# GpSimd's additions regrouped: two gathers, then four small additions, in every batch of a recommendation tower

## The edit

GpSimd's order becomes: two gathers, then two `x_half` additions, then two `x_fold` additions, each of the latter for one gather (16 columns out, where one of 32 served two gathers). The two folds come right behind the two halves that they read. Before an even gather k, gathers k-4 and k-3 must have landed; before an odd one nothing is waited for. The first batch has these additions too, and there VectorE reduces `x_fold`, and TensorE and VectorE wait for `x_halved` in place of the landings. There are 512 additions of each kind, in place of 448 and 224.

```diff
             def halve(k):
...
                 pool.wait_ge(gather_landed[k % IN_FLIGHT], (k // IN_FLIGHT + 1) * 16)
-                if k < FIRST_K:
-                    return
-                if k >= FIRST_K + GATHERS:
-                    pool.wait_ge(x_folded, (k - GATHERS - FIRST_K) // 2 + 1)
+                if k >= GATHERS:
+                    pool.wait_ge(x_folded, k - GATHERS + 1)
                 nc.gpsimd.tensor_tensor(x_half[:, t, f, :], at[:, 0:D // 2], at[:, D // 2:D], ALU.add).then_inc(x_halved, 1)
 
-            def fold(j):
-
-                G, t = divmod(j, TILES)
-                if 2 * j < FIRST_K:
-                    return
-                pool.wait_ge(x_halved, 2 * j + 2 - FIRST_K)
-                if t == 0:
+            def fold(k):
+                G, n = divmod(k, GATHERS)
+                t, f = divmod(n, 2)
+                pool.wait_ge(x_halved, k + 1)
+                if n == 0 and G >= GR:
                     pool.wait_ge(x_summed, G - GR + 1)
-                nc.gpsimd.tensor_tensor(x_fold[:, G % GR, t, :, :], x_half[:, t, :, 0:D // 4],
-                                        x_half[:, t, :, D // 4:D // 2], ALU.add).then_inc(x_folded, 1)
+                nc.gpsimd.tensor_tensor(x_fold[:, G % GR, t, f, :], x_half[:, t, f, 0:D // 4],
+                                        x_half[:, t, f, D // 4:D // 2], ALU.add).then_inc(x_folded, 1)
 
             for k in range(NQ * STAGES * GATHERS):
...
-                if k >= IN_FLIGHT:
+                if k >= IN_FLIGHT and k % 2 == 0:
                     halve(k - IN_FLIGHT)
-                if k > IN_FLIGHT and (k - IN_FLIGHT) % 2 == 0:
-                    fold((k - IN_FLIGHT) // 2 - 1)
+                    halve(k - IN_FLIGHT + 1)
+                    fold(k - IN_FLIGHT)
+                    fold(k - IN_FLIGHT + 1)
                 if n == 0 and G >= GR:
                     pool.wait_ge(tr_filled, place_of_stage(q - 1, a))
-                    if q == 1:
-                        pool.wait_ge(x_summed, G - GR + 1)
-                    else:
-                        pool.wait_ge(x_halved, (G - GR + 1) * GATHERS - FIRST_K)
+                    pool.wait_ge(x_halved, (G - GR + 1) * GATHERS)
...
             def sum_x(q, a, n):
                 G = q * STAGES + a
-                if q == 0:
-                    for landed in gather_landed:
-                        dve.wait_ge(landed, (G + n) * GATHERS // IN_FLIGHT * 16)
-                    nc.vector.tensor_reduce(z_nat[:, 0, :, 2 * a:2 * a + 2],
-                                            gathered[:, :, G % GR, :].rearrange("p t (f n) -> p t f n", n=D),
-                                            axis=AX.X, op=ALU.add).then_inc(x_summed, 1)
-                    return
-                dve.wait_ge(x_folded, (G + n - STAGES) * TILES)
+                dve.wait_ge(x_folded, (G + n) * GATHERS)
...
             def transpose(q, a):
                 G, n = q * STAGES + a, STAGES_AT_ONCE[q]
-                if q == 0:
-                    for landed in gather_landed:
-                        pe.wait_ge(landed, (G + n) * GATHERS // IN_FLIGHT * 16)
-                else:
-                    pe.wait_ge(x_halved, (G + n) * GATHERS - FIRST_K)
+                pe.wait_ge(x_halved, (G + n) * GATHERS)
```

More of the change, by code:

```diff
@@ L258, in dlrm_tower @@
         LAST = NQ - 1
-        FIRST_K = STAGES * GATHERS
         def place(what, q, n):
@@ L326, in _ @@
             for k in range(NQ * STAGES * GATHERS - IN_FLIGHT, NQ * STAGES * GATHERS, 2):
-                fold(k // 2 - 1)
                 halve(k)
                 halve(k + 1)
-            fold(NQ * STAGES * TILES - 1)
+                fold(k)
+                fold(k + 1)
         @block.sync
@@ L496, in turned_product @@
                 p, first = q * NS + STEP_OF[q]["turned", i], COLS * TURNED[c][0]
-                if t == 0 and q == 0:
-                    for landed in gather_landed:
-                        dve.wait_ge(landed, (first + COLS) * GATHERS // IN_FLIGHT * 16)
-                elif t == 0:
-                    dve.wait_ge(x_halved, (q * STAGES + first + COLS) * GATHERS - FIRST_K)
+                if t == 0:
+                    dve.wait_ge(x_halved, (q * STAGES + first + COLS) * GATHERS)
                 dve.wait_ge(step_done, p + 1)
```

## The program it belongs to

```python
e = jnp.stack([tbl_0[ids[:, 0]], ..., tbl_31[ids[:, 31]]], axis=1)   # 2048 x 32 x 64, fp32
...
z = jnp.sum(x, axis=-1)                                  # x is e
outer = jnp.einsum('bpd,pde,bpe->bp', x[:, II, :], kernels, x[:, JJ, :])
z = jnp.concatenate([z, outer], axis=1)
...
h = jnp.concatenate([z, dense_ctx], axis=1)
h = jnp.maximum(h @ W_top1 + b_top1, 0.0)
h = jnp.maximum(h @ W_top2 + b_top2, 0.0)
y = h @ W_top3
```

## Where the time went without the edit

| | before |
|---|---|
| time | 831.4 us (831.37 to 831.56) |
| profiled execution | 831.46 us, span 829.7 us, granted clock 0.992 |
| busy, share of span | PE 94%, DVE 86%, ACT 82%, POOL (GpSimd) 79% |
| chain that ended last, by engine | POOL 52%, PE 24%, issue 14%, DMA 5%, DVE 3% |
| of it, gathers (L322), x_half (L292), x_fold (L302) | 37%, 11%, 4% |
| gathers | 512, mean 956 ns |
| x_half additions, 32 columns | 448, mean 262 ns |
| x_fold additions, 32 columns | 224, mean 256 ns |

### Profiler output for the unedited kernel

The page is one execution under the profiler, slowest core; times in us unless marked ns, Lnnn a source line. Parts: engine busy times, 40 slices in busy tenths (PEclk is TensorE's granted clock), DMA queues, the critical chain, the costliest instruction groups (busy, mean ns, idle before and its releaser), DMA issues.

```text
span 829.7 us, 20855 instructions
## 1 busy us (share of the span) xinstructions
PE 775.8 (94%) x5904; PEld 452.1 (54%) x5904; DVE 715.8 (86%) x684; ACT 683.4 (82%) x5282; POOL 652.9 (79%) x1190
## 2 busy tenths in 40 slices
PE   0399988999999999999999999999999999999998
PEld 0245444565555655556555555555555655555556
DVE  0279997889998899989999899898999899998992
ACT  0058996899879997799887998799977998789984
POOL 6776888888888888888888888888888888886000
PEclk9889999999999999999999999999999999999999
DMA  4545111111111111111111111111111111110000
GB/s 133 175 130 166 25 25 23 22 24 24 24 24 24 24 24 23 24 24 24 23 26 22 23 24 24 23 24 25 23 25 23 23 24 23 26 23 18 2 2 1
DMA packets 19972, 28.78 MB, mean 35 GB/s; under 512 B 8968, under 2 KB 9616, under 8 KB 18960
## 3 DMA queue, kind: packets, MB, share of 16 engines
q0 software_dynamic: 16384, 16.81, 10.4%
q1 hardware_dynamic: 3472, 10.63, 3.8%
HBM read 27.40 MB, written 0.01 MB: 33 GB/s over the span
## 4 chain that ended last, share of the span: by engine, by line
POOL 52%; PE 24%; issue 14%; DMA 5%; DVE 3%; POOLq 1%; ACT 0%; DVEq 0%
POOL gathered L322 37%; POOL x_half L292 11%; PE m_ps L662 8%; PE m_ps L646 6%; DMA gathered<-in_tbl,idx 5%; POOL x_fold L302 4%; PE acc L676 3%; PE tr L587 3%; DVE prod L490 1%; PE tr L568 1%; PE m_ps L587 1%; DVE z_turned L523 1%; DVE turned_act L515 1%; PE tr L601 1%; POOLq L291 1%
## 5 line engine op out<-in xcount | busy, mean ns | idle before, releaser
L424 ACT ACTIVATE turned_act<-turned_act 128x64 f32<-128x64 f32 x2560 | 611.7, 244 | 3.9 <-DVE turned_act L515 3.9
L322 POOL DMA_INDIRECT gathered<-in_tbl,idx x512 | 489.4, 956 | 100.7 <-issue 39.7
L424 ACT ACTIVATION_READ_ACCUMULATOR turned_act<-turned_act 128x1 f32 x2560 | 487.7, 190 | 0.0
L490 DVE TENSOR_TENSOR prod<-m_ps,x_t 128x1024 f32<-128x1024 f32 x256 | 308.0, 1216 | 25.6 <-PE m_ps L648 25.4
L646 PE MATMUL m_ps<-x_t,k_sb 64*128 64x256 f32 x1024 | 271.2, 392 | 4.5 <-DVE turned_dve L515 2.6
L648 PE MATMUL m_ps<-x_t,k_sb 64*128 64x256 f32 x1024 | 271.6, 392 | 0.0
L662 PE MATMUL m_ps<-k_sb,x_t 64*128 64x512 f32 x1024 | 257.5, 609 | 1.4 <-DVE turned_dve L515 0.6
L646 PEld LDWEIGHTS m_ps<-x_t,k_sb 64*128 64x128 f32 x1024 | 185.5, 189 | 116.0 <-issue 77.3
L515 DVE TENSOR_TENSOR turned_act<-m_ps,gathered 128x1024 f32<-128x1024 f32 x160 | 192.6, 1216 | 16.3 <-POOL x_half L292 6.3
L648 PEld LDWEIGHTS m_ps<-x_t,k_sb 64*128 64x128 f32 x1024 | 185.3, 189 | 0.0
L676 PE MATMUL acc<-prod,sel 128*32 128x256 f32 x2048 | 137.5, 386 | 0.6 <-DVE prod L490 0.5
(11 more groups left out here) (37 smaller groups left out, 158.5 us busy)
## 6 DMA issues: line engine op xcount, KB each, us to landing
gathered<-in_tbl,idx POOLq DMA_INDIRECT x512
k_sb<-in_kmat SPq DMA_DIRECT2D x7, 1024.0 KB, 4.8
w_sb<-in_w SPq DMA_DIRECT2D x1, 1280.0 KB, 9.1
k_sb<-in_kmat SPq DMA_DIRECT2D x2, 256.0 KB, 3.4
k_sb<-in_kmat SPq DMA_DIRECT2D x1, 512.0 KB, 5.0
w_sb<-in_w SPq DMA_DIRECT2D x1, 512.0 KB, 11.0
idx<-in_ids SPq DMA_DIRECT2D x1, 256.0 KB, 2.8
z_sb<-in_dense_t SPq DMA_DIRECT2D x8, 16.0 KB, 1.7
```

Of the source, the lines that this page charges most:

```text
L322: nc.gpsimd.indirect_dma_start(out=gathered[:, t, G % GR, f * D:(f + 1) * D], out_offset=None, in_=tables[2 * (STAGES - 1 - a) + f], in_of ...
L424: last = nc.scalar.activation(row, row, ACT.Copy, accum_out=z_turned[:, q % 2, t, 16 * c + n:16 * c + n + 1])
L490: nc.vector.tensor_tensor(prod[:, r % PR, :, :].rearrange("p u (e n) -> p u e n", e=2), m_ps[:, p % MR, :, :].rearrange("p u (e n) -> p u ...
```

## On the chip

Slower: a run takes 11.7% more time than it did.

The kernel after takes 927.9 us (median of 8 runs, 927.58 to 929.42) against 831.4; the ratio is 1.1165, 95% interval 1.1152 to 1.1177. It is slower by about 96 us. The profiled execution took 929.4 us, one of the longer ones.

What follows compares the result with a forecast made beforehand. The prediction took GpSimd's instruction stream to bound the kernel. 831 us before, plus 69 for 224 later pairs and 27 for the first batch, with landing waits and reserves cancelling, gave 927 us, range 900 to 960.

Steps and rivals of the forecast that it cites:

- The sum, 927 us: Whole kernel: 831 before, plus 69 for the later pairs and 27 for the first batch, gives 927 us.
- 0.05 us for the order: Later pairs: gathers back to back stand 1.24 us apart, against 1.40 with an addition between, so that filling is lost.
- 0.21 for a fourth addition: GpSimd's later pairs: the change puts a fourth addition into each pair, at a step of 0.21 us.
- 0.05 for fresh results: Later pairs: folds read what was written just before, so 0.05 us a pair is allowed, 3.27 to 3.32.
- GpSimd bounds the kernel, and all of its delay reaches the end: Whole kernel: GpSimd's instruction stream is the chain; VectorE and TensorE already wait for it, so all 69 + 27 us count.
- What matters is that an addition between two gathers is almost free: GpSimd's gathers: 1.24 us apart back to back, 1.40 with an addition between; the change gives that filling up.
- A later pair takes 3.32 us, 69 us in all: Later batches: each pair of gathers goes from 3.01 to 3.32 us, 0.31 over 224 pairs, 69 us.
- The first batch costs 27 us: First batch: with additions a pair goes from 2.48 to 3.32 us, 0.84 over 32 pairs, 27 us.
- Landings cost a few us more: GpSimd's waits for gathers to land, about 5 us each in the first batch: 4 us on top of 8.2.
- The other 4 us, which were taken off for reserves of TensorE and VectorE: TensorE and VectorE: small reserves no longer needed take off as much as the landings add, 4 us.
- Four additions might issue 0.03 us apart, and the time be 776 to 815: GpSimd's later pairs take 2.73 us, giving 63 us back: about 776 us, or 815 with TensorE nearly full; faster 0.05.

## Looking back

### Why the prediction held, and which terms were off

**The main cause.** The 96 us come from GpSimd's own instruction stream, which sets the time of the whole kernel and which the change made longer. From run to run the last gather's start moves by up to 101 us, and what follows it stays within 66 to 71 us. Four parts were measured one behind the other; the three steps between the kernel before and the kernel after are single runs:

| step | time, us | adds, us |
|---|---|---|
| before | 831 | |
| the fold split in two of 16 columns, old order | 863 | 32 |
| and two gathers together, then the additions, folds one pair late | 871 | 8 |
| and the folds right behind the halves that they read | 907 | 36 |
| and the additions in the first batch as well | 928 | 21 |

Taken against the kernel before on the same chip, the four are 32, 7, 38 and 20 us.

So in this order of steps the dearest part is neither the added work nor the new order but that a fold now reads what was written just before. It shows at the first gather of each stage, which has two or three waits of its own: 0.43 to 0.46 us lie idle before it where 0.16 did, 34 us over the 112 stages. Two single gathers with 2.19 us of idle time in place of 0.30 add 3.8 us. With the folds one pair later, and the same instructions and waits, all these gaps are gone and the kernel takes 891.5 us in place of 927.9. That the folds follow right behind the halves which they read is thereby shown as the cause. How it makes the gaps isn't shown. That GpSimd comes to the waits of the gather only when the folds are let go is the likely way; gathers with a third wait show a gap only 0.03 us longer than those with two.

**The sum, 927 us: its closeness is in part luck.** The mechanism and the range held, but that the sum lies 1 us from the 927.9 measured comes from terms that cancel. By the prediction's own steps a later pair becomes longer by 0.05 us for the order, 0.21 for a fourth addition and 0.05 for fresh results, over 224 pairs 11, 47 and 11 us. Measured, these were 7, 32 and 38. So the largest cost was put at 11 us, and two others were put too high. In the trace the later batches cost 12 us more than forecast, the first batch 6.5 less, and the stretch behind the last gather became 3.4 us shorter.

**"GpSimd bounds the kernel, and all of its delay reaches the end": right.** The first batch's additions make the 65th gather start 20.5 us later, and leaving them out takes 20.7 us off. TensorE's slack is visible the other way: its transposes waited 44.3 us for gathered rows before (34.5 for landings, 9.8 for GpSimd's first addition) and 98.5 us after, all for that addition. The lower clock (mean 0.992 before, 0.954 after) goes with that waiting. It doesn't set the time: GpSimd waited for TensorE only 4.4 us in all, and behind the last gather, where GpSimd is nearly done, the kernel after needs 66.4 us and the one before 69.8.

**"What matters is that an addition between two gathers is almost free": right as a reading, but it matters least.** Two gathers back to back stand 1.26 us apart, with an addition between them 1.40, and the new order alone costs 0.06 us a pair, 7 to 8 of the 96 us. The trace gives the reason as far as rows go: 0.30 us are idle between two gathers, and an addition of 0.26 us lies there with 0.16 idle behind it.

**"A later pair takes 3.32 us, 69 us in all": the mis-sized term.** It measured 3.20 in one pair of a stage and 3.50 in the other, 3.36 on average over 224 pairs (752.06 / 224), 81 us. The steps were priced too high and the wait too low: four additions took 0.97 us to the next gather and not 1.04, since a fold of 16 columns is 0.04 us shorter than one of 32, while the 0.05 us a pair allowed for reading fresh results was 0.30 once a stage, so 0.15 a pair.

**"The first batch costs 27 us": too much, 20.5.** Before, its gathers were not all 1.24 us apart: 64 of them took 84.9 us, 2.65 a pair, because some waited for landings. These waits were a reserve that the additions filled.

**"Landings cost a few us more": wrong in direction.** The prediction put 4 us of waits on top of 8.2; they cost 3.5 us in all. The 5 us from a gather to its landing came from the chain of waits, which shows the longest ones; in the kernel after the median of all gathers is 2.5 us. The other 4 us, which were taken off for reserves of TensorE and VectorE, are near the 3.4 us by which the stretch behind the last gather became shorter; no run shows that the two are the same thing.

**"Four additions might issue 0.03 us apart, and the time be 776 to 815": not so.** Two first additions in a row take 0.46 us and two folds 0.39, so they start about 0.21 and 0.18 us apart.

**When an addition waits for the one ahead.** The Trainium skill, GPSIMD Engine Reference, § 2.1 Instruction dispatch, has that an instruction's completion holds back whatever waits on its semaphore, but not the next instruction of the engine. The trace agrees: a first addition of 0.26 us is followed after 0.21 by the next, while a fold that needs two first additions starts 0.54 us after the first of them, and 0.42 after it where it needs only that one. It is also 0.42 where the folds come one pair late and need neither.

### What to carry to other kernels

When one in-order engine sets the rhythm, price its stream from start to start and not by busy time: here GpSimd's busy time grew by 44 us and the kernel by 96. Look for gaps that an instruction can fill for nearly nothing, and let a step read what an earlier round wrote rather than what the instruction before has just written (36 us here). When a forecast comes out, compare its terms one by one: here several that were too high hid one that was too low. Many short instructions cost more than their columns, so halving a width is not halving a time.

### What was not expected of the hardware

- A gather with two or three waits, nearly none of which the profile shows as open (nine gathers waited for TensorE, 4.4 us in all), started 0.27 to 0.30 us later behind two folds that waited on fresh results, and not at all later behind the same folds one pair late; a gather without waits showed no such gap behind fresh folds either (0.16).
- A GpSimd addition of 16 columns takes 0.18 us of the stream, one of 32 columns 0.21: two of the former cost 0.14 us more than one of the latter.
- The costs of two changes can overlap: alone the split costs 32 us and the new order with wide folds 72, together 77. A split fold waits for one half and the wide one for both, and the 0.12 us a pair by which the wide one starts later are 27 of the 28 us between the two sums.
